# Second attention stage of an audio tower: the key-side mask moved from TensorE matmuls to GpSimd affine selects

## The chip, the cores and the metric

One core of one Trainium2 chip. The time is device microseconds (us) of one execution of the whole program; the kernel before was run three times, and one more execution was profiled.

## The reference

The program takes audio features `x` (4 batches, 128 channels, 750 steps) through five blocks, each added to a running `h` (4 x 750 x 256): a tokenizer with two exponential averages, a single-head attention, a 16-head causal attention with a dense and a mixture-of-experts feed-forward part, a 16-head **local** attention, and a quantised feed-forward part. The change lies in the fourth:

```python
idx = jnp.arange(Tx)
dist = idx[None, :] - idx[:, None]
allowed = (dist <= 0) & (dist >= -(w - 1))          # w = 128
scores = jnp.einsum('bhqd,bhkd->bhqk', q, k) / jnp.sqrt(jnp.float32(d))   # d = 16
scores = jnp.where(allowed[None, None], scores, -jnp.inf)
weights = jax.nn.softmax(scores, axis=-1)
out = jnp.einsum('bhqk,bhkd->bhqd', weights, v)
```

So a query attends to itself and the 127 keys before it.

## The kernel before, in words

`stage_heads` builds both 16-head stages: stage b (causal, `local=False`) and stage d (local, `local=True`). Time is cut into NT = 6 tiles of TT = 125 rows, the heads into GROUPS = 4 groups of HG = 4 heads. For each batch and group stage d makes two passes over the scores, in a pipeline over all engines.

**First pass** (step "first", 11 units a group). PE multiplies queries by keys (L984, up to 252 columns) and adds a mask by a matmul of the identity with a table of 0 and -1e30 (L987). DVE takes the negated maximum of each row from PSUM (L1418). After the last unit, "maxima" (L1431 to L1440) splits the maxima in three bf16 parts with five small DVE instructions, "turn" transposes them on PE (L1001) and copies them on DVE (L1447), and "max_in" writes them by three DMAs that ACT issues (L1148) into three more rows of `q_st`.

**Second pass** (step "second", N_SEC = 11 units a group). Now keys lie on the partitions: PE multiplies keys by queries with the maxima already subtracted (L1020), and adds the mask by a second matmul, identity by `mask_k` (L1024). For key tiles 0 to 4 there are two units each, a and b, of two heads x 252 queries (250 for tile 4): the tile's own 125 queries, and the 127 after them that still see a key of it. Tile 5 has one unit of four heads x 125. That is 24 score matmuls and 24 mask matmuls a group. The units alternate between two PSUM banks. ACT takes the exponential of each unit into `probs` (L1162), which has two buffers, one a key tile. The step "weigh" (L1043) then multiplies `probs` by the values, whose 17th column is 1 and gives the sum of the weights; no division comes before it. "weighed" copies the result out (DVE, L1454). Later "back", "oT" and "wo" (L1055, L1062, L1070) normalise and project the rows.

**The front of the next batch** runs in the same stretch: "norm", "uT", "qk", "v" (PE L160 to L162), rotary products on DVE (L1291), their sums on POOL (step "cut", L1201 and L1203, 750 columns each), and a split into three bf16 parts, of which the third is made by POOL (L1205, 1500 columns). In batch 0 POOL also rounds four pieces of the later weights (step "w8", L1215); it takes two powers a batch (steps "norm" and "final").

**The order of the work** is a list written by hand: every step of a batch has a position in units of one group, the list is sorted, and each engine goes through it in that one order, strictly. An engine that waits holds everything behind it. Within a group `weigh_group` sets the positions: the seconds of key tile j come before "weigh" of tile j-1, so PE has one tile of other work between asking for exponentials and using them:

```python
for k, (jj, h0, nh, n, c0) in enumerate(seconds):
    if jj == j:
        steps.append((at_col, ("second", (g, k))))
        at_col += nh * (n + TT)
if j >= 1:
    steps.append((at_col, ("weigh", (g, j - 1))))
```

PE's second unit waits for the exponential two units back (its bank); ACT's exponential of tile j waits for "weigh" of tile j-2 (its buffer).

## Time and profile before

| | |
|---|---|
| median of 3 runs | 1911.55 us (1911.25 to 1912.59) |
| the profiled execution | 1908.81 us, its span 1907.0 us |
| mean granted TensorE clock over the span | 0.868 |
| PE busy (matmuls) | 1471.0 us, 77% |
| DVE / ACT / POOL busy | 1140.2 (60%) / 692.1 (36%) / 309.2 us (16%) |
| PE time in the mask matmuls L1024 of stage d | 93.3 us, 384 instructions |
| stage d, from its first PE instruction | 1347.5 us on the span |

Busy time of overlapping instructions is counted once in an engine's total, but the time of each is its own from start to end; since matmuls are pipelined, the duration of one (278 ns) is longer than the distance between the starts of two. The second passes of the four batches run from about 1411.8 to 1781.6 us. Below, their 16 head groups are counted from 0, by the start of the first second unit of each: group 4 at 1511.6, 5 at 1549.9, 7 at 1594.9, 14 at 1759.5, 15 at 1772.2 us.

### The profile page before, as it was taken

How to read it: one execution, taken by the hardware profiler on the slowest of the kernel's cores; microseconds unless marked ns; L12 is line 12 of the kernel's file. 1: busy time of each engine (PE TensorE's matmuls, PEld its weight loads, DVE VectorE, ACT ScalarE, POOL GpSimd, SP SyncE). 2: the span in 40 equal slices, each digit the busy share in tenths (PEclk: the TensorE clock that was granted, in tenths of full speed). 3: DMA queues.
4: the chain of work that ended last, by engine and by line, in shares of the span. 5: the costliest groups of instructions: out<-in, count | busy, mean ns of one | idle time of the engine just before them, and what ended most of it. 6: DMA issues, size and time to landing. Idle time of an engine off the chain costs nothing. (4 is left out here: it accounts for less than half of the span.)

```text
span 1907.0 us, 32104 instructions
## 1 busy us (share of the span) xinstructions
PE 1471.0 (77%) x10886; PEld 1160.6 (61%) x10886; DVE 1140.2 (60%) x2529; ACT 692.1 (36%) x1404; POOL 309.2 (16%) x226
## 2 busy tenths in 40 slices
PE   1578784688978978887498998796268888889575
PEld 1467774455645646654387887685256766668435
DVE  2666643676676576673464443664566675767476
ACT  0122232254534434444354553332122423333275
POOL 1111003304004003200000004632302220200000
PEclk9688896798978978989699999898687988999878
DMA  2000003506117116110631333211256342230001
GB/s 94 1 1 1 0 1 99 156 14 192 27 36 201 28 34 194 58 33 2 212 122 64 101 102 85 80 33 41 86 121 191 84 125 74 85 99 16 3 0 65
DMA packets 102296, 141.11 MB, mean 74 GB/s; under 512 B 30285, under 2 KB 91062, under 8 KB 102134
## 3 DMA queue, kind: packets, MB, share of 16 engines
q1 hardware_dynamic: 86006, 120.79, 21.7%
q0 software_dynamic: 12672, 13.45, 2.6%
q10 hardware_dynamic: 3456, 4.77, 0.8%
q8 instruction: 94, 1.54, 0.3%
q14 instruction: 68, 0.56, 0.1%
HBM read 77.03 MB, written 61.27 MB: 73 GB/s over the span
## 5 line engine op out<-in xcount | busy, mean ns | idle before, releaser
L1162 ACT ACTIVATE b_probs<-b_ps 125x500 f32<-125x500 f32 (+1 forms) x352 | 187.2, 568 | 154.0 <-PE b_ps L1024 134.4
L1418 DVE TENSOR_REDUCE b_neg<-b_ps 125x1 f32<-125x500 f32 (+3 forms) x304 | 183.5, 644 | 74.5 <-PE b_ps L990 65.3
L984 PE MATMUL b_ps<-b_k_st,b_q_st 96*125 96x500 bf16 (+3 forms) x512 | 150.3, 338 | 46.8 <-DMA b_k_st<-scratch_stacks 20.5
L1162 ACT ACTIVATE d_probs<-d_ps 125x504 f32<-125x504 f32 (+1 forms) x176 | 100.4, 589 | 180.1 <-PE d_ps L1024 161.5
L1020 PE MATMUL b_ps<-b_q_st,b_k_st 99*125 99x500 bf16 (+3 forms) x512 | 146.7, 338 | 14.0 <-ACT b_probs L1162 11.7
L1418 DVE TENSOR_REDUCE d_neg<-d_ps 125x2 f32<-125x504 f32 (+2 forms) x176 | 115.2, 677 | 65.5 <-PE d_ps L987 59.9
L984 PE MATMUL d_ps<-d_k_st,d_q_st 96*125 96x252 bf16 (+2 forms) x384 | 100.7, 295 | 37.5 <-DMA d_k_st<-scratch_stacks 30.8
L984 PEld LDWEIGHTS b_ps<-b_k_st,b_q_st 96*125 96x125 bf16 x512 | 73.8, 149 | 88.1 <-DVE b_neg L1418 29.0
L1020 PE MATMUL d_ps<-d_q_st,d_k_st 99*125 99x252 bf16 (+2 forms) x384 | 95.5, 284 | 24.6 <-DMA d_q_st<-d_negT 12.7
L160 PE MATMUL c_ps<-c_hd,c_dw_hi 128*128 128x500 f32 x192 | 78.6, 410 | 40.5 <-DVE c_dw_lo L1949 20.5
L1020 PEld LDWEIGHTS b_ps<-b_q_st,b_k_st 99*125 99x125 bf16 x512 | 68.5, 146 | 57.7 <-ACT b_probs L1162 40.7
L1043 PE MATMUL b_ps<-b_probs,b_v_ext 125*32 125x238 f32 (+6 forms) x1408 | 99.8, 399 | 0.2
L987 PE MATMUL d_ps<-d_mask_q,identb 125*125 125x252 bf16 (+2 forms) x384 | 97.3, 286 | 0.0
L1024 PE MATMUL d_ps<-d_mask_k,identb 125*125 125x252 bf16 (+2 forms) x384 | 93.3, 278 | 0.0
L984 PEld LDWEIGHTS d_ps<-d_k_st,d_q_st 96*125 96x125 bf16 x384 | 57.2, 152 | 53.5 <-DMA d_k_st<-scratch_stacks 31.1
L1925 POOL DMA_INDIRECT c_rows<-scratch_slot_out,slot x48 | 62.3, 1298 | 163.4 <-DMA scratch_slot_out<-c_obufs 149.7
L160 PE MATMUL c_ps<-c_ew_hi,c_g_hi 128*128 x216 | 78.7, 364 | 5.3 <-DVE h L1942 3.6
L1024 PE MATMUL b_ps<-b_mask_k,identb 125*125 125x125 bf16 x384 | 81.8, 230 | 0.0
L161 PE MATMUL c_ps<-c_hd,c_dw_hi 128*128 128x500 f32 x192 | 77.9, 406 | 0.0
L1020 PEld LDWEIGHTS d_ps<-d_q_st,d_k_st 99*125 99x125 bf16 x384 | 55.0, 145 | 37.2 <-ACT d_probs L1162 15.5
L162 PE MATMUL c_ps<-c_hd,c_dw_lo 128*128 128x500 f32 x192 | 77.4, 403 | 0.0
L990 PE MATMUL b_ps<-b_mask_q,identb 125*125 125x125 bf16 x384 | 77.1, 234 | 0.0
(383 smaller groups left out, 4033.4 us busy)
## 6 DMA issues: line engine op xcount, KB each, us to landing
scratch_stacks<-b_part SPq DMA_DIRECT2D x48, 375.0 KB, 4.5
scratch_stacks<-d_part SPq DMA_DIRECT2D x48, 375.0 KB, 4.6
b_q_st<-scratch_stacks SPq DMA_DIRECT2D x16, 562.5 KB, 4.8
b_k_st<-scratch_stacks SPq DMA_DIRECT2D x16, 562.5 KB, 6.7
d_q_st<-scratch_stacks SPq DMA_DIRECT2D x16, 562.5 KB, 4.9
d_k_st<-scratch_stacks SPq DMA_DIRECT2D x16, 562.5 KB, 6.4
c_xrows<-scratch_slots SPq DMA_DIRECT2D x54, 128.0 KB, 2.0
c_ew_raw<-in_L_ffn_ew_dram SPq DMA_DIRECT2D x24, 256.0 KB, 6.7
```

The costliest lines, as they stand in the source:

```text
L160: eng.matmul(out, lhs[0], rhs[0], start=first, stop=False)
L161: eng.matmul(out, lhs[0], rhs[1], start=False, stop=False)
L162: return eng.matmul(out, lhs[1], rhs[0], start=False, stop=last)
L984: mm = pe.matmul(out, q_st[0:STACK, hh, i * TT:(i + 1) * TT], k_st[0:STACK, hh, k0:k0 + n], start=True, stop=True)
L987: mm = pe.matmul(out, identb[:TT, :TT], mask_q[:, mc:mc + n], start=False, stop=True, skip_group_check=True)
L990: mm = pe.matmul(out[:, n - TT:n], identb[:TT, :TT], mask_q[:], start=False, stop=True, skip_group_check=True)
L1020: mm = pe.matmul(out, k_st[0:ROWS, hh, j * TT:(j + 1) * TT], q_st[0:ROWS, hh, q0:q0 + n], start=True, stop=True)
L1024: mm = pe.matmul(out[:, 0:w], identb[:TT, :TT], mask_k[:, 0:w], start=False, stop=True, skip_group_check=True)
L1043: mm = pe.matmul(ps[32 * e:32 * e + 32, 4 + bank, a0 - s0:a1 - s0], v_ext[:, j, g * HG + e, :], probs[:, (g * NT + j) % 2, e, a0 - q0:a1 - ...
L1162: act.activation(dst, second_out(x, unit), ACT.Exp).then_inc(c["exp"].sem, 1)
L1418: dve.tensor_reduce(dst, ps[:TT, bank, 0:per * n].rearrange("p (m n) -> p m n", n=n), AX_X, ALU.max, negate=True).then_inc(free_sem(t, p), 1)
L1925: pool.indirect_dma_start(rows[k][:, i], None, scratch["slot_out"], bass.IndirectOffsetOnAxis(ap=slot[:, k, i:i + 1], axis=0))\
```

## The change

In stage d the second pass no longer issues the mask matmuls. POOL, once the exponential of a unit is there, sets the masked entries of `probs` to 0 in place: one affine select on the tile's own 125 columns (keep where query >= key), and one on the 127 columns after them (keep where query - key <= 127). "weigh" waits for POOL's new count `cut_off` instead of ACT's `exp`. The first pass keeps its masks, stage b stays as it was. POOL's third-part subtraction of the front is taken out of the step "cut" and put in a step "cut_rest", a quarter of a group later. The exponential is thus taken of unmasked scores minus the maximum over the allowed ones. (A hunk that counts `cut_off` and one that makes the semaphore `seen` are left out.)

```diff
@@ -750,6 +752,8 @@
             t0 = FRONT_AT + 0.36 - GROUPS + 0.35 * n
             steps_of_batch += over(t0, t0 + 0.30, [("qk", (n, ec, s)) for s in range(2) for ec in range(KC)])
             steps_of_batch += [(t0 + 0.33, ("cut", (n,)))]
+            if local:
+                steps_of_batch += [(t0 + 0.58, ("cut_rest", (n,)))]
@@ -1019,7 +1023,7 @@
                         q0 = j * TT + c0
                         mm = pe.matmul(out, k_st[0:ROWS, hh, j * TT:(j + 1) * TT], q_st[0:ROWS, hh, q0:q0 + n],
                                        start=True, stop=True)
-                        if c0 == 0:
+                        if c0 == 0 and not local:
                             w = min(mask_w, n)
                             mm = pe.matmul(out[:, 0:w], identb[:TT, :TT], mask_k[:, 0:w], start=False, stop=True,
                                            skip_group_check=True)
@@ -1028,7 +1032,7 @@
 
                     g, j = args
                     last = g * N_SEC + max(k for k, s in enumerate(seconds) if s[0] == j)
-                    pe.wait_ge(c["exp"].sem, at("exp", t, which, last + 1))
+                    pe.wait_ge(c["cut_off" if local else "exp"].sem, at("cut_off" if local else "exp", t, which, last + 1))
                     if g == 0:
                         pe.wait_ge(c["v"].sem, at("v", t, which, j // 2 + 1))
                     if j == 0 and (g >= 1 or not (isinstance(t, int) and t == 0)):
@@ -1201,6 +1205,11 @@
                         pool.tensor_tensor(rot[:, 0], prod[:, 0], prod[:, 1], ALU.subtract)\
                             .then_inc(c["rope_sum"].sem, 1)
                         pool.tensor_tensor(rot[:, 1], prod[:, 2], prod[:, 3], ALU.add).then_inc(c["rope_sum"].sem, 1)
+                    if not local:
+                        pool.wait_ge(c["part1"].sem, at("part1", t, which, n + 1))
+                        pool.tensor_tensor(part[2][:, n], rest[:], part[1][:, n], ALU.subtract).then_inc(c["part2"].sem, 1)
+                elif kind == "cut_rest":
+                    (n,) = args
                     pool.wait_ge(c["part1"].sem, at("part1", t, which, n + 1))
                     pool.tensor_tensor(part[2][:, n], rest[:], part[1][:, n], ALU.subtract).then_inc(c["part2"].sem, 1)
                 elif kind == "w8" and isinstance(t, int) and t == 0 and which == 0 and args[0] >= 3:
@@ -1214,6 +1223,21 @@
                         pool.wait_ge(q["w_shift"], k - 3)
                         pool.tensor_scalar(q["wq"][:, (k - 4) // 2, k % 2 * PIECE:(k % 2 + 1) * PIECE], q["raw"][:], -ROUND,
                                            None, ALU.add).then_inc(q["w_used"], 1)
+                elif kind == "second" and local:
+                    g, k = args
+                    j, h0, nh, n, c0 = seconds[k]
+                    x = g * N_SEC + k
+                    pool.wait_ge(c["exp"].sem, at("exp", t, which, x + 1))
+                    pool.sem_inc(seen, 1)
+                    own = probs[:, (g * NT + j) % 2, h0:h0 + nh, 0:TT]
+                    last = pool.affine_select(out=own, in_=own, compare_op=ALU.is_ge, fill=0.0, base=0,
+                                              pattern=[[0, nh], [1, TT]], channel_multiplier=-1)
+                    if n > TT:
+                        far = probs[:, (g * NT + j) % 2, h0:h0 + nh, TT:n]
+                        last = pool.affine_select(out=far, in_=far, compare_op=ALU.is_ge, fill=0.0,
+                                                  base=WINDOW - 1 - TT, pattern=[[0, nh], [-1, n - TT]],
+                                                  channel_multiplier=1)
+                    last.then_inc(c["cut_off"].sem, 1)
                 elif kind == "final":
                     pool.wait_ge(c["f_mv"].sem, at("f_mv", t, which))
                     pool.tensor_tensor(q["ve"][:], q["ve"][:], half[:], ALU.pow).then_inc(c["f_pow"].sem, 1)
```

PE, around key tiles 1 to 3 of a group with nothing else beside the first pass (stage d). Before:

```order
L984 MATMUL d_ps<-d_k_st,d_q_st 125x252
L987 MATMUL d_ps<-d_mask_q,identb 125x252
L1011 REGISTER_ALU
L1020 MATMUL d_ps<-d_q_st,d_k_st 125x252
L1024 MATMUL d_ps<-d_mask_k,identb 125x252
L1020 MATMUL d_ps<-d_q_st,d_k_st 125x252
L1024 MATMUL d_ps<-d_mask_k,identb 125x252
L1011 REGISTER_ALU
L1020 MATMUL d_ps<-d_q_st,d_k_st 125x252
L1024 MATMUL d_ps<-d_mask_k,identb 125x252
L1020 MATMUL d_ps<-d_q_st,d_k_st 125x252
L1024 MATMUL d_ps<-d_mask_k,identb 125x252
L1043 MATMUL d_ps<-d_probs,d_v_ext 32x252 x4
```

And the same place now:

```order
L988 MATMUL d_ps<-d_k_st,d_q_st 125x252
L991 MATMUL d_ps<-d_mask_q,identb 125x252
L1015 REGISTER_ALU
L1024 MATMUL d_ps<-d_q_st,d_k_st 125x252 x2
L1015 REGISTER_ALU
L1024 MATMUL d_ps<-d_q_st,d_k_st 125x252 x2
L1035 REGISTER_ALU
L1047 MATMUL d_ps<-d_probs,d_v_ext 32x252 x4
```

Between two "weigh" steps four matmuls are left of eight; everything else keeps its place, four lines further down in the file.

POOL, over the two front steps "cut" of the next batch, at the end of one group and the beginning of the next. Before:

```order
L1201 TENSOR_TENSOR d_rot<-d_prod 128x750
L1203 TENSOR_TENSOR d_rot<-d_prod 128x750
L1205 TENSOR_TENSOR d_part<-d_rest,d_part 128x1500
L1201 TENSOR_TENSOR d_rot<-d_prod 128x750
L1203 TENSOR_TENSOR d_rot<-d_prod 128x750
L1205 TENSOR_TENSOR d_part<-d_rest,d_part 128x1500
```

And now:

```order
L1205 TENSOR_TENSOR d_rot<-d_prod 128x750
L1207 TENSOR_TENSOR d_rot<-d_prod 128x750
L1233 AFFINE_SELECT d_probs<-d_probs 125x2x125
L1237 AFFINE_SELECT d_probs<-d_probs 125x2x125
L1233 AFFINE_SELECT d_probs<-d_probs 125x4x125
L1214 TENSOR_TENSOR d_part<-d_rest,d_part 128x1500
L1233 AFFINE_SELECT d_probs<-d_probs 125x2x125
L1237 AFFINE_SELECT d_probs<-d_probs 125x2x127
L1205 TENSOR_TENSOR d_rot<-d_prod 128x750
L1207 TENSOR_TENSOR d_rot<-d_prod 128x750
L1233 AFFINE_SELECT d_probs<-d_probs 125x2x125
L1237 AFFINE_SELECT d_probs<-d_probs 125x2x127
```

The selects stand between the long subtractions and sums, and wait behind them where they come due at the same time.

## Rows read from the trace of the kernel before

**Rows 1.** The page, part 1: each engine over the whole span.
```profile
PE 1471.0 (77%) x10886; PEld 1160.6 (61%) x10886; DVE 1140.2 (60%) x2529; ACT 692.1 (36%) x1404; POOL 309.2 (16%) x226
```

**Rows 2.** Busy time by stretch; each stretch is one head group of stage d.
```profile
core 0: us, PE busy (x) PEld busy (x) DVE busy (x) ACT busy (x) POOL busy (x), PEclk, DMA share, GB/s
...
1511.60:1549.90 38.30, 34.25 (x273) 28.46 (x272) 29.56 (x65) 11.35 (x21) 6.96 (x4) 0.91 0.19 62
1549.90:1578.40 28.50, 21.05 (x184) 15.34 (x181) 20.38 (x50) 8.38 (x14) 7.39 (x4) 0.84 0.58 163
...
1594.90:1617.00 22.10, 18.91 (x206) 15.48 (x202) 13.73 (x32) 8.25 (x17) 0.00 (x0) 1.00 0.37 95
...
1759.50:1772.20 12.70, 11.67 (x139) 8.65 (x140) 6.82 (x15) 6.28 (x11) 0.00 (x0) 1.00 0.01 3
1772.20:1784.80 12.60, 10.85 (x124) 7.49 (x125) 2.89 (x6) 6.05 (x12) 0.00 (x0) 0.99 0.01 1
```

**Rows 3.** The page, part 5: the second pass's mask matmuls of stage d.
```profile
L1024 PE MATMUL d_ps<-d_mask_k,identb 125*125 125x252 bf16 (+2 forms) x384 | 93.3, 278 | 0.0
```

**Rows 4.** PE in order of time through one head group: start us, us, instruction.
```profile
1594.94 0.32 PE L1020 MATMUL d_ps<-d_q_st,d_k_st 99*125 99x252 bf16 x1
...
1598.61 0.63 PE L1043 MATMUL d_ps<-d_probs,d_v_ext 125*32 125x252 f32 x8
...
1599.66 0.27 PE L1020 MATMUL d_ps<-d_q_st,d_k_st 99*125 99x252 bf16 x1
1599.77 0.27 PE L1024 MATMUL d_ps<-d_mask_k,identb 125*125 125x252 bf16 x1
1599.88 0.27 PE L1020 MATMUL d_ps<-d_q_st,d_k_st 99*125 99x252 bf16 x1
...
1600.63 0.63 PE L1043 MATMUL d_ps<-d_probs,d_v_ext 125*32 125x252 f32 x8
...
1602.22 0.63 PE L1043 MATMUL d_ps<-d_probs,d_v_ext 125*32 125x252 f32 x8
...
1609.28 0.39 PE L160 MATMUL d_ps<-d_w_hi,d_uT_hi 128*125 128x256 f32 x1
```

**Rows 5.** PE again, where the granted clock was the lower level.
```profile
1580.17 0.42 PE L1020 MATMUL d_ps<-d_q_st,d_k_st 99*125 99x252 bf16 x1
1580.38 0.42 PE L1024 MATMUL d_ps<-d_mask_k,identb 125*125 125x252 bf16 x1
```

**Rows 6.** ACT in order of time: the two exponentials of key tile 2.
```profile
1600.38 1.07 ACT L1162 ACTIVATE d_probs<-d_ps 125x504 f32<-125x504 f32 x2 [1.51 <-PE d_ps L1024]
```

**Rows 7.** Groups of POOL by line and shape: xcount, busy us, mean ns, idle before.
```profile
L1201 POOL TENSOR_TENSOR d_rot<-d_prod 128x750 f32<-128x750 f32 x8 | 12.1, 1517 | 94.1 <-DVE d_prod L1291 94.1
...
L1215 POOL TENSOR_SCALAR q_wq<-q_raw 128x1024 bf16<-128x1024 f32 x4 | 11.1, 2780 | 32.1 <-ACT q_raw L1138 32.1
...
L427 POOL MEMSET a_decay<- 128x750 f32 x1 | 0.7, 725 | 2.6 <-issue 2.6
...
L2314 POOL TENSOR_SCALAR_AFFINE_SELECT ident<-ident 128x128 f32<-128x128 f32 x1 | 0.3, 283 | 7.4 <-issue 7.4
...
L2312 POOL MEMSET ident<- 128x128 f32 x1 | 0.2, 205 | 0.3 <-POOLq L2383 0.3
```

**Rows 8.** DVE in order of time: the first maxima instruction in two groups, and the last.
```profile
1455.21 0.60 DVE L1431 TENSOR_TENSOR d_neg<-d_neg 125x4 f32<-125x4 f32 x1
...
1586.49 0.16 DVE L1431 TENSOR_TENSOR d_neg<-d_neg 125x4 f32<-125x4 f32 x1 [0.29 <-DVE d_neg L1418]
...
1587.33 0.18 DVE L1440 TENSOR_TENSOR d_neg_part<-d_neg_rest,d_neg_part 125x24 bf16<-125x24 f32 x1
```

**Rows 9.** POOL in order of time, around the first of those two.
```profile
1452.77 3.03 POOL L1205 TENSOR_TENSOR d_part<-d_rest,d_part 128x1500 bf16<-128x1500 f32 x1 [4.30 <-DVE d_part L1313]
```

**Rows 10.** PE in order of time: a turn, and the first work after the last weigh.
```profile
1588.33 0.38 PE L1001 MATMUL d_ps<-identb,d_neg_part 125*12 125x125 bf16 x4
...
1782.67 1.14 PE L1055 MATMUL d_ps<-ident,d_pv_sb 128*125 128x128 f32 x8 [1.06 <-DVE d_pv_sb L1454]
```

More of the change, by code:

```diff
@@ L704, in stage_heads @@
         set_const = m.sem(f"{L}_set_const")
+        if local:
+            seen = m.sem("d_seen")
         SENT_BATCH = 16 * 2 * NT
@@ L752, in stage_heads @@
             steps_of_batch += [(t0 + 0.33, ("cut", (n,)))]
+            if local:
+                steps_of_batch += [(t0 + 0.58, ("cut_rest", (n,)))]
         if not local:
@@ L776, in stage_heads @@
                      neg=GROUPS, neg_part=4 * GROUPS, negT=2 * GROUPS,
-                     neg_in=48 * GROUPS, sec_mm=GROUPS * N_SEC, exp=GROUPS * N_SEC, pv_mm=GROUPS * NT, pv_sb=GROUPS,
+                     neg_in=48 * GROUPS, sec_mm=GROUPS * N_SEC, exp=GROUPS * N_SEC, cut_off=GROUPS * N_SEC, pv_mm=GROUPS * NT, pv_sb=GROUPS,
                      rden=NT, o=NT, oT=NT, h=NT, r_max=1, r_sub=1, r_exp=1, r_sum=1, r_inv=1, r_prob=1, top_v=NT,
```

## Prediction

> **What bounds the kernel now.** I read the engine totals first: PE is busy 77% of the span, POOL 16% [rows 1]. Averages hide stages, so next the stretches of stage d. In group 7 PE is busy 18.91 of 22.10 us; group 14 has 11.67 of 12.70; groups 4 and 5, which carry the next batch's front and the last batch's rows, 34.25 of 38.30 and 21.05 of 28.50 [rows 2]. PE is the bound in most of the stage, with short waits; POOL does nothing at all in groups 7, 14 and 15, and about 7 us in 4 and 5. ACT has 8.25 of 22.10 us, DVE 13.73. So PE columns taken away are worth their time, if what replaces them is ready in PE's order.
>
> **What is removed.** 384 mask matmuls, 93.3 us by their own durations [rows 3]. That sum overstates: starts lie 0.11 us apart at the full granted clock (1599.66, 1599.77, 1599.88) [rows 4] and 0.21 at the lower level [rows 5]. A group has 20 masks of 250 or 252 columns and 4 of 125, which I take at half: 20 x 0.11 + 4 x 0.055 = 2.42 us, and 16 groups 38.7 us. The granted clock in these rows is between 0.84 and 1.00 [rows 2]; at a mean of 0.92 it is 38.7/0.92 = 42 us. This is the most the change can give. Their weight loads go too, and cost nothing: at 0.11 us a step they lie under the matmuls.
>
> **What is added.** POOL gets 21 affine selects a group (two for each of ten units, one for tile 5), 336 in all. The trace has one on 128 columns, 0.283 us [rows 7]. How it grows to 250 is not shown, so it is bounded by POOL's other operations [rows 7]. Lowest: memset, 0.205 us at 128 and 0.725 at 750, is 0.84 ns a column, giving 0.283 + 122 x 0.00084 = 0.39 us. Highest within reason: strict proportion, 0.283 x 250/128 = 0.55 us (the two-tensor operations show it, 1.517 us for 750 columns [rows 7] and 3.03 for 1500 [rows 9]). Beyond that stands the one-input tensor_scalar, 2.78 us for 1024, 2.7 ns a column, which would be 0.68 us; but the select at 128 is already below that rate (0.35). Where a select lies between the two I take 0.43 us, nearer to memset, since it too streams one tensor. With 0.06 us for the semaphore a unit of two selects is **u = 0.92 us**; the bounds are u = 0.78 and 1.2, the far end 1.45.
>
> The Trainium skill (GPSIMD Engine Reference, Performance pitfalls for Q7 kernels) gives compare-and-select bodies 1.03 cycles an element if unrolled and 2.03 if not; at the 1.2 GHz of its Specifications section, added to the 283 ns, these would be estimated at 0.39 and 0.49 us, and no row here tells which.
>
> **The new chain in a group.** Take group 7 from its first second unit (0) to its last weigh (14.34 us later, 1594.94 to 1609.28), all at the full clock, PE never idle [rows 2, 4]. Without masks it has 11.92. Unit starts without any stall would be: a0 0, b0 0.71, a1 1.37, b1 2.03, weigh 0 2.79, a2 3.84, b2 4.06, weigh 1 4.37, a3 4.93, b3 5.20, weigh 2 5.52, a4 6.28, b4 7.36, weigh 3 8.11, weigh 4 10.37 (measured starts, such as 3.67 for weigh 0, 5.69 and 7.28 for the next two [rows 4], minus 0.22 for each unit before them). ACT starts its exponential 0.50 us after a unit's start (in the rows 0.72: 1599.66 to 1600.38, less two masks) and needs 0.59, or 0.48 for the second of a pair (1.07 for two) [rows 6]. POOL starts 0.1 later and PE 0.1 after POOL; both hops are estimates.
> - Tile 0: exponential done 1.09, POOL 1.19 to 2.11 and, with b0, to 3.03. Weigh 0 at 3.13 in place of 2.79: **0.34 lost**.
> - Tile 1: POOL goes on to 4.87. Weigh 1 at 4.97 in place of 4.37 + 0.34: **0.26 lost**.
> - Tile 2: a2 at 4.18, exponential done 5.27, POOL 5.37 to 7.21. Weigh 2 at 7.31 in place of 5.52 + 0.60: **1.19 lost**. Here PE has only b2, weigh 1, a3 and b3 to do meanwhile.
> - Tiles 3 to 5: first-pass units lie between; POOL is done with tile 3 at 9.05 and tile 4 at 11.26, PE comes at 9.90 and 12.16. Nothing lost.
>
> So 1.79 of 2.42 us go back as waits and the group gains **0.6 us**. By the same steps u = 0.78 gives 1.2 us gained, u = 1.2 loses 0.5 (0.90 + 0.82 + 1.25 in waits), u = 1.07 is the break-even, and at 1.45 POOL itself is the bound: 1.19 + 10 u + 1.2 + 0.4 = 17.3 us, 3.0 lost. Loads of the queue decide, not averages: at u = 0.92 POOL works 10 of 13.7 us.
>
> **The 16 groups.**
> - 7 and 11, the same make: 0.6 each, **1.2**.
> - 6 and 10 begin at the lower clock, where a mask costs 0.21 (group 6 shows it [rows 5]) and PE gives POOL time; only the wait at tile 2 stays: 1.5 each, **3.0**.
> - 2 and 3 begin at the lower clock too, but hold the later weights' pieces, 2.78 us each on POOL in front of selects [rows 7]: 1.0 each, **2.0**.
> - 12 and 13, with the last batch's rows between the tiles: 2.1 and 1.2, **3.3**.
> - 14 and 15 have little or no first pass. POOL's 10 x 0.92 + 0.8 + 1.19 + 0.45 = 11.6 us bounds both. 14 takes 12.7 now [rows 2], 15 about 9.4, from 1772.2 to the end of the last weigh at 1782.67 - 1.06 [rows 10]: +1.1 and -2.2, **-1.1**.
> - 0, 4 and 8 are long (38.3 us for six tiles, 6 a tile [rows 2]): PE has more than u to do between asking and using. Masks 2.42/0.91 = 2.7, less 0.5 for selects behind the rotary sums (two of 1.517 us on POOL [rows 7]): 2.2 each, **6.6**.
> - 1, 5 and 9 hold POOL's other sums, the 3.03 us subtraction in the middle of tile 2, and the power of "final", for which POOL also waits on DVE: 2.7 less 1.5, 1.2 each, **3.6**.
>
> Sum 18.6 us, less 1.5 for the shared-port waits below: **17 us**. The moved subtraction costs nothing where it lands: the split's DMAs need it only for first-pass units over a group (12 us or more) later; in the old place POOL would have waited 4.3 us [rows 9] with selects behind it. In the lead-in of batch 0 it changes no order. So the profiled execution goes from 1908.81 to about 1891.8, and the median, 2.7 higher, from 1911.55 to **1894.5 us**.
>
> **The rivals.**
> - *Selects are dear.* At u = 1.2 the sums become about -0.5 x 2 (7, 11), +0.6 (6, 10), 0 (2, 3), +1.5 (12, 13), 12.7 and 9.4 against 15.0 each: -7.9 (14, 15), +5.1 and +1.2: about -1, 1912. From there on it is slower: at u = 1.45, with 3 us lost in each plain group and 13 in 14 and 15 together, about -31, 1942. For it: an affine select has to form an index for each column, and POOL's only measured one-input arithmetic has 2.7 ns a column. Against it: 283 ns at 128 columns. It decides above u = 1.2, a select of 0.57 us.
> - *POOL and DVE shut each other out.* The first maxima instruction usually takes 0.16 us, but once 0.60, and that one ended (1455.81) just when POOL's two-input subtraction did (1455.80) [rows 8, 9]. With POOL busy three quarters of a group, each of the five maxima instructions could wait a select, 5 x 0.43 = 2.1 us before the turn, which in the rows starts 0.8 us after the last of them (1587.51 to 1588.33) [rows 8, 10]; 1.3 x 11 groups takes 14 of the 17 us: 1908. Against it: PE's own new wait at tile 2 lies before the turn and covers most of it, so I count 1.5 us. The Trainium skill (SBUF — State Buffer, Who interferes with whom) says that a DVE instruction with two SBUF inputs, or in a two-port mode, and a GpSimd one that reads SBUF exclude each other for a whole instruction; by that rule the row above is no accident, and this rival is the cost of it.
> - *POOL keeps up everywhere.* If uneven tiles even out, the full 42 us come: 1870. Against it: tile 2 loses 1.2 us even at u = 0.78.
>
> **How the numbers follow.** About 0.2% (3.8 us) can be told from no change. Forecast, u between 0.78 and 1.07: 1883 (29 us: 0.6 more in each group and in 14 and 15 about 1.5) to 1904, chance 0.60. Nearly all gained: 0.06. Port waits: 0.14, half of it within 3.8 us. Dear selects: 0.20, of which 0.13 is slower by over 0.2%. A range from 1879 to 1914 leaves out under 2 in 10. Faster 0.73, same 0.11, slower 0.16.
>
> **What would show it.** No L1024 mask rows; 336 selects with a mean near 0.45 us; PE waiting on POOL at L1047, mostly in key tile 2, about 1.2 us each; group 7 at about 13.7 us for what took 14.34; group 15 longer. Wrong if the mean select is over 0.57 us, if L1431 to L1440 grow to the length of a select and PE waits at the turn, or if PE's granted clock falls in the groups that are now at 1.00, since a mask-free PE has more gaps.

## The result and the profile after: 1.3% slower

The changed kernel takes **1935.45 us** (median of 4 runs, 1931.18 to 1939.18) against 1911.4 us for the kernel before beside it (4 runs, 1906.62 to 1912.59): ratio 1.013, 95% interval 1.0103 to 1.0157. I had predicted 1894.5 us and a range of 1879 to 1914. Run again later, unedited (`after_again`), it had 1.0103 (1.008 to 1.0125), a loss of some 20 us. The medians of the kernel before moved between 1903 and 1911 us from one set of runs to the next, so the sums of cost below go by the ratios to the kernel run beside each.

The profiled execution took 1935.68 us, its span is 1933.8. Its engine totals (page, part 1), for [rows 1]:

```profile
PE 1454.3 (75%) x10502; PEld 1134.8 (59%) x10502; DVE 1150.4 (59%) x2529; ACT 691.1 (36%) x1404; POOL 448.3 (23%) x562
```

PE lost 384 matmuls but only 16.7 us of busy time. Where the time came from is read by stretches. First the busy time of the 16 head groups together, of before and of after (start and end, length, then busy us of each engine, granted clock, DMA):

```profile
1411.80:1781.60 369.80, 325.59 (x3044) 258.04 (x3042) 247.60 (x543) 131.22 (x234) 56.07 (x30) 0.91 0.31 88
```
```profile
1426.10:1809.70 383.60, 300.50 (x2660) 222.35 (x2657) 257.78 (x542) 130.78 (x234) 194.44 (x366) 0.86 0.30 85
```

The groups got 13.8 us longer. PE's busy time fell by 25.1 us, not by 38.7, and its idle time rose from 44.2 to 83.1 us. Since the granted clock has two levels, its mean gives the time at the lower one: (1 - 0.91) x 2 x 369.8 = 67 us before and (1 - 0.86) x 2 x 383.6 = 107 us after ("half-clock time" below; 65 and 109 counted from the records). Of the 26.8 us between the two spans 14.1 lie in stages a and b:

```profile
26.90:934.80 907.90, 688.49 (x5230) 510.94 (x5230) 561.66 (x1303) 320.48 (x653) 145.63 (x105) 0.84 0.22 62
```
```profile
25.70:947.70 922.00, 698.23 (x5230) 519.61 (x5231) 562.08 (x1303) 320.59 (x653) 145.72 (x105) 0.83 0.22 61
```

The code of these stages is the same in both, with 5230 matmuls each. In `after_again` the same stretch took 909.3 us, and 905 to 917 in the other experiments. It differs from execution to execution (half-clock time in it is 284 us before, 318 after and 293 in `after_again`); I don't count it to the change. Stage d alone, from its first PE instruction to the first of the stage behind it, took 464.6 us before, 479.1 after and 479.2 in `after_again`. (Before's profiled execution was itself a long one in stage d: its groups 0 to 3 took 99.8 us, and 94.2, 94.3 and 96.9 in three kernels below that have the same code there. That is how 14.5 us of stage d and a ratio worth 20 go together. Group 1 alone took 23.5 us in before and 19.5 to 20.4 in those three.)

**The selects themselves are as priced.** Groups of POOL by line and shape:

```profile
L1233 POOL TENSOR_SCALAR_AFFINE_SELECT d_probs<-d_probs 125x250 f32<-125x250 f32 x160 | 72.1, 450 | 128.8 <-ACT d_probs L1166 128.8
...
L1237 POOL TENSOR_SCALAR_AFFINE_SELECT d_probs<-d_probs 125x254 f32<-125x254 f32 x128 | 54.9, 429 | 0.0
...
L1233 POOL TENSOR_SCALAR_AFFINE_SELECT d_probs<-d_probs 125x500 f32<-125x500 f32 x16 | 10.2, 636 | 18.7 <-ACT d_probs L1166 18.7
```

0.43 us was predicted for one of 250 columns; the median is 0.41, and starts lie 0.36 apart. The shapes shown and 32 of L1237 with 250 columns make 336. The wait at key tile 2 of a plain group is there too, shorter than the 1.19 us worked out (PE in order of time):

```profile
1627.59 0.63 PE L1047 MATMUL d_ps<-d_probs,d_v_ext 125*32 125x252 f32 x8 [0.74 <-POOL d_probs L1237]
```

Group by group (us, from the first second unit of one to that of the next; the last ends with its last weigh; the stretches shown in profile lines may end 0.1 us sooner; groups 0 to 3 are the first batch, and so on), with some of the experiments:

| group | 0 | 1 | 2 | 3 | 4 | 5 | 6 | 7 | 8 | 9 | 10 | 11 | 12 | 13 | 14 | 15 | sum |
|---|---|---|---|---|---|---|---|---|---|---|---|---|---|---|---|---|---|
| before | 32.3 | 23.5 | 20.4 | 23.6 | 38.2 | 28.6 | 16.5 | 22.1 | 40.2 | 28.5 | 15.8 | 18.7 | 20.9 | 18.3 | 12.7 | 9.5 | 369.8 |
| after | 31.9 | 29.6 | 27.4 | 25.2 | 37.7 | 29.9 | 13.1 | 17.5 | 44.4 | 30.5 | 13.1 | 17.5 | 19.2 | 21.7 | 12.4 | 12.5 | 383.6 |
| no_mask | 30.6 | 23.8 | 18.7 | 22.2 | 36.7 | 28.4 | 14.5 | 16.6 | 44.5 | 28.2 | 13.8 | 16.6 | 18.9 | 18.2 | 11.0 | 11.7 | 354.4 |
| no_reload | 32.8 | 29.0 | 19.2 | 27.6 | 37.0 | 30.7 | 13.2 | 17.5 | 44.7 | 30.6 | 13.2 | 17.5 | 19.2 | 21.7 | 12.4 | 12.7 | 379.1 |
| early_par | 31.8 | 27.3 | 18.9 | 25.4 | 37.7 | 29.9 | 13.1 | 17.5 | 44.3 | 30.7 | 13.1 | 17.5 | 19.2 | 21.7 | 12.4 | 12.7 | 373.3 |
| back_half | 31.2 | 20.4 | 21.7 | 20.9 | 39.4 | 28.2 | 14.6 | 17.5 | 43.7 | 28.6 | 15.3 | 17.5 | 20.9 | 18.3 | 12.7 | 9.5 | 360.4 |

Groups 6, 7, 10, 11 and 12, in which POOL has nothing else to do, got shorter (how much of that is their own comes with `back_half`). What was lost is in 1, 2, 3, 5, 8, 9, 13 and 15. The largest single wait is in group 2, on POOL in order of time:

```profile
1483.38 0.64 POOL L1233 TENSOR_SCALAR_AFFINE_SELECT d_probs<-d_probs 125x500 f32<-125x500 f32 x1 [2.52 <-ACT d_probs L1166]
1490.76 0.72 POOL L1220 PARTITION_ALL_REDUCE q_top<-q_peak  x2 [6.74 <-ACT d_probs L1166]
...
1496.86 0.41 POOL L1237 TENSOR_SCALAR_AFFINE_SELECT d_probs<-d_probs 125x254 f32<-125x254 f32 x1
1504.39 2.80 POOL L1224 TENSOR_SCALAR q_wq<-q_raw 128x1024 bf16<-128x1024 f32 x1 [7.12 <-issue]
```
```profile
1508.72 1.07 PE L1047 MATMUL d_ps<-d_probs,d_v_ext 125*32 125x137 f32 x16 [8.27 <-POOL d_probs L1237]
```

The step "w8" has POOL take a maximum over all partitions (L1220) for the scale of the later weights. An instruction that changes POOL's configuration (MODIFY_POOL_CONFIG, not counted as busy) stands before the maximum, at 1483.97, and before the next ordinary arithmetic, at 1497.29; each time POOL does nothing for 6.8 and 7.1 us, and selects wait behind both. (The row of 6.74 us names ACT; ACT had long been done.) The 12 selects between the two have no such gap in front of them. Before, both gaps lay in waits for DVE and ACT (9.49 us before L1211, 12.73 before L1215), with nobody behind them.

### The profile page after: what moved, and what is told of

It reads as the page before. It is cut to its first block and busy times, and to the rows that moved or that the text cites. A ratio compares the mean times of both kernels' runs of the same rounds, so it can differ in the third digit from the quotient of the medians.

```text
span 1933.8 us, 31982 instructions
## 1 busy us (share of the span) xinstructions
PE 1454.3 (75%) x10502; PEld 1134.8 (59%) x10502; DVE 1150.4 (59%) x2529; ACT 691.1 (36%) x1404; POOL 448.3 (23%) x562
## 3 DMA queue, kind: packets, MB, share of 16 engines
q1 hardware_dynamic: 86006, 120.79, 21.7%
## 5 line engine op out<-in xcount | busy, mean ns | idle before, releaser
L988 PE MATMUL d_ps<-d_k_st,d_q_st 96*125 96x252 bf16 (+2 forms) x384 | 104.4, 303 | 43.4 <-DMA d_k_st<-scratch_stacks 31.2
L1233 POOL TENSOR_SCALAR_AFFINE_SELECT d_probs<-d_probs 125x250 f32<-125x250 f32 (+1 forms) x176 | 82.2, 467 | 147.5 <-ACT d_probs L1166 147.5
L160 PE MATMUL c_ps<-c_hd,c_dw_hi 128*128 128x500 f32 x192 | 78.7, 410 | 40.9 <-DMA c_hd<-scratch_hdT 20.9
L1047 PE MATMUL b_ps<-b_probs,b_v_ext 125*32 125x238 f32 (+6 forms) x1408 | 101.6, 404 | 0.2
L1949 POOL DMA_INDIRECT c_rows<-scratch_slot_out,slot x48 | 62.3, 1297 | 163.6 <-DMA scratch_slot_out<-c_obufs 149.8
L1047 PE MATMUL d_ps<-d_probs,d_v_ext 125*32 125x252 f32 (+5 forms) x1024 | 67.1, 360 | 42.1 <-POOL d_probs L1237 38.4
L1024 PE MATMUL d_ps<-d_q_st,d_k_st 99*125 99x252 bf16 (+2 forms) x384 | 74.1, 296 | 14.2 <-ACT d_probs L1166 11.8
```

The costliest lines, as they stand in the source:

```text
L160: eng.matmul(out, lhs[0], rhs[0], start=first, stop=False)
L988: mm = pe.matmul(out, q_st[0:STACK, hh, i * TT:(i + 1) * TT], k_st[0:STACK, hh, k0:k0 + n], start=True, stop=True)
L1024: mm = pe.matmul(out, k_st[0:ROWS, hh, j * TT:(j + 1) * TT], q_st[0:ROWS, hh, q0:q0 + n], start=True, stop=True)
L1047: mm = pe.matmul(ps[32 * e:32 * e + 32, 4 + bank, a0 - s0:a1 - s0], v_ext[:, j, g * HG + e, :], probs[:, (g * NT + j) % 2, e, a0 - q0:a1 - ...
L1233: last = pool.affine_select(out=own, in_=own, compare_op=ALU.is_ge, fill=0.0, base=0, pattern=[[0, nh], [1, TT]], channel_multiplier=-1)
```

## The experiments

The ratio is to the kernel before, run beside each on the same chip.

| kernel | median us | ratio, 95% interval |
|---|---|---|
| no_mask | 1891.26 | 0.9928 [0.9907, 0.9949] |
| both | 1931.01 | 1.0149 [1.0108, 1.019] |
| beside | 1926.86 | 1.0131 [1.0091, 1.0171] |
| rest_old | 1923.77 | 1.0113 [1.0069, 1.0158] |
| after_again | 1923.72 | 1.0103 [1.008, 1.0125] |
| no_reload | 1919.57 | 1.0085 [1.0057, 1.0112] |
| early_par | 1914.12 | 1.0051 [1.003, 1.0071] |
| early_both | 1918.02 | 1.0078 [1.0049, 1.0107] |
| filled | 1914.8 | 1.0055 [1.0029, 1.0081] |
| front_half | 1907.32 | 1.0003 [0.999, 1.0016] |
| back_half | 1901.3 | 0.9976 [0.9961, 0.9991] |
| picked | 1901.63 | 0.9998 [0.998, 1.0016] |

**no_mask: what the masks are worth.** The second pass has no mask at all, neither on PE nor on POOL.

```diff
-                    pe.wait_ge(c["cut_off" if local else "exp"].sem, at("cut_off" if local else "exp", t, which, last + 1))
+                    pe.wait_ge(c["exp"].sem, at("exp", t, which, last + 1))
...
-                    own = probs[:, (g * NT + j) % 2, h0:h0 + nh, 0:TT]
-                    last = pool.affine_select(out=own, in_=own, compare_op=ALU.is_ge, fill=0.0, base=0,
-                                              pattern=[[0, nh], [1, TT]], channel_multiplier=-1)
...
```

> The changed kernel without its selects (so stage d masks nothing in the second pass, and the weights of keys that are not allowed stay in the sums); weigh waits for the exponential as before. If only POOL's place in the chain costs time, the 16 head groups lose their whole mask time: about 42 us less than before, near 1869 us. If a PE with fewer columns is granted the lower clock more often, part of that is given back with no POOL work at all: half-clock time in the groups' stretch rises above the 65 us of the kernel before, and the time is 1880 us or more.

Measured: 14.6 us faster (0.9928; the interval is 10 to 18 us), not 42. The stretch of the groups, and in it group 7 and group 15:

```profile
1407.00:1761.30 354.30, 292.66 (x2660) 218.43 (x2658) 245.91 (x543) 130.61 (x234) 56.04 (x30) 0.89 0.32 92
1582.00:1598.50 16.50, 16.45 (x182) 12.98 (x179) 10.99 (x21) 7.57 (x15) 0.00 (x0) 1.00 0.49 128
...
1749.80:1761.30 11.50, 11.24 (x88) 5.68 (x88) 0.80 (x1) 5.95 (x11) 0.00 (x0) 0.50 0.01 1
```

PE's busy time is 32.9 us lower than before and not 38.7, its idle time 17.4 higher: that leaves 15.5 us in the groups. Half-clock time is 80 us, where before has 65, as the expectation had it for the clock, but waits take the larger part. Group 7 has the full effect (16.6 for the 18.7 us that the same group takes with masks where it does not wait). Groups 1, 5, 9 and 13 gain nothing: 23.8, 28.4, 28.2, 18.2. Group 8 is 4.3 longer: a wait at the batch boundary that stood before it, at the end of group 7 (3.2 us), comes later and longer. PE in before, then in `no_mask`:

```profile
1617.03 0.36 PE L1020 MATMUL d_ps<-d_q_st,d_k_st 99*125 99x252 bf16 x1 [3.22 <-issue]
```
```profile
1606.83 0.47 PE L986 MATMUL d_ps<-d_k_st,d_q_st 96*125 96x252 bf16 x1 [5.32 <-DVE d_neg L1425]
```

And group 15 runs wholly at the lower level of the clock. It has 24 matmuls fewer than before and no select, PE hardly waits in it (11.24 of 11.50 us), and it takes 2 us more than before's 9.5: here the clock alone costs time. So the ceiling of the prediction was nearly three times too high (two to four by the interval), before any select.

**both: selects beside masks.** After, with the mask matmuls back.

```diff
-                        if c0 == 0 and not local:
+                        if c0 == 0:
```

> The changed kernel with the mask matmuls put back: PE has all its old columns and still waits for POOL's selects, which now find entries that are already 0. If the loss is the chain through POOL (waits at weigh), it costs that chain in full: groups of the plain kind lose 1.8 us each and those with POOL's long operations more, 30 to 50 us over before, 1940 to 1960 us. If the loss is the clock of a PE with fewer columns, this kernel keeps the clock up and is hardly slower than before, under 1925 us.

```profile
1409.80:1805.20 395.40, 332.25 (x3044) 264.28 (x3042) 253.19 (x543) 131.56 (x234) 196.80 (x366) 0.89 0.29 83
```

It lies between the two expectations (1940 to 1960 for the chain, under 1925 for the clock). Against before this has the selects' waits in full: 23 us more in stage d (487.6). Against after it has 38.7 us of matmuls more, and takes 8.5 us longer there: PE's idle time is 63.2 instead of 83.1 us, and half-clock time 89 instead of 109 (121 in `after_again`).

**beside: selects nobody waits for.** Masks on PE as before (read from the table `mask_q`); POOL does two selects a unit, from a table to `mask_k`, which nobody reads any more; the second is not shown.

```diff
...
+                    pool.affine_select(out=mask_k[:, 0:2 * TT], in_=cos[:TT, 0:2 * TT], compare_op=ALU.is_ge, fill=0.0,
+                                       base=0, pattern=[[1, 2 * TT]], channel_multiplier=-1)\
+                        .then_inc(c["cut_off"].sem, 1)
...
-                        if c0 == 0 and not local:
+                        if c0 == 0:
...
```

> Masks on PE as before, and two selects of 250 columns a unit on POOL whose result nobody uses (input a constant table, output the unused mask_k table, in bf16); weigh waits for the exponential. If POOL and DVE keep each other out, or if POOL's rotary sums and subtractions come late behind selects, this alone costs time: 5 to 15 us over before. If only the wait of weigh matters, it is within 4 us of before.

```profile
1465.00:1499.30 34.30, 19.60 (x166) 14.47 (x166) 11.33 (x24) 8.35 (x13) 14.50 (x30) 0.66 0.48 121
```
```profile
1475.68 0.72 POOL L1220 PARTITION_ALL_REDUCE q_top<-q_peak  x2 [8.66 <-issue]
...
1489.99 2.80 POOL L1224 TENSOR_SCALAR q_wq<-q_raw 128x1024 bf16<-128x1024 f32 x1 [7.16 <-issue]
```

It is as slow as after, and slower than the 5 to 15 us expected. Group 2 alone has 34.3 us for 20.4, although no matmul waits for a select: POOL is late with L1224, ACT waits for that before it takes the next weights, and PE waits for the exponential behind it (6.81 and 7.89 us). In plain groups the selects cost nothing: 22.2, 18.7, 20.9, 12.7 and 9.5 us in groups 7, 11, 12, 14, 15, before's to 0.1 us; groups 5 and 9 have 32.7 and 31.3 for 28.6 and 28.5. This also tests the **port rival**. Two of its signs are there: in after, a select of 1.47 us beside DVE's two-input L1335, and the second cast among the five maxima instructions (L1438 before) 604 ns in place of 178:

```profile
1584.93 1.47 POOL L1233 TENSOR_SCALAR_AFFINE_SELECT d_probs<-d_probs 125x250 f32<-125x250 f32 x1 [2.13 <-ACT d_probs L1166]
```
```profile
L1462 DVE CAST d_neg_part<-d_neg_rest 125x24 bf16<-125x24 f32 x16 | 9.7, 604 | 0.6
```

That is 0.43 us once a group. In `beside`, where the last of the five, L1464, has 548 ns and L1462 246, the plain groups show no cost at all. The Trainium skill (SBUF — State Buffer, Who interferes with whom) says that a copy or cast of DVE can enter a two-port mode and then excludes GpSimd, and that a DVE instruction with two SBUF inputs contends with a GpSimd one that reads. By that rule, the rows agree.

**rest_old: the moved subtraction.** After, with POOL's third-part subtraction back in "cut".

```diff
-            if local:
-                steps_of_batch += [(t0 + 0.58, ("cut_rest", (n,)))]
```

> The changed kernel with POOL's third-part subtraction back in the step cut. I held that in its old place POOL waits 4.3 us for DVE and ACT with selects behind it, twice in three batches: 5 to 15 us slower than the changed kernel. If the moved step is what hurts (it now stands in the middle of key tile 2), this is faster than the changed kernel.

Stage d took 479.5 us against 479.2: no difference, where I expected 5 to 15 us. Groups 4, 5, 8 and 9 have 38.5, 30.6, 44.5 and 30.6.

**no_reload and early_par: POOL's configuration.** `no_reload` replaces the maximum over partitions by a product with 1 on POOL, so that the weights' scales are per partition and no configuration changes; `early_par` keeps the maximum and moves pieces 0 to 3 of "w8" into the lead-in of batch 0, ahead of all selects. `after_again` is the changed kernel beside them.

```diff
-                            pool.partition_all_reduce(q["top"][:, w:w + 1], q["peak"][:, w:w + 1], P,
-                                                      bass.bass_isa.ReduceOp.max).then_inc(q["w_step"], 1)
+                            pool.tensor_scalar(q["top"][:, w:w + 1], q["peak"][:, w:w + 1], 1.0, None,
+                                               ALU.mult).then_inc(q["w_step"], 1)
```
```diff
...
+            steps_of_batch += [(at_ - GROUPS, (name, (k,))) for k, pair in enumerate(
+                ((0.03, 0.65), (0.66, 1.03), (1.035, 1.34), (1.35, 2.5))) for at_, name in zip(pair, ("w8_in", "w8"))]
...
```

> The changed kernel itself, unedited. In its profiled run the two stages ahead of the change, whose code is the same, took 922 us from first matmul to first matmul against 908 before, and 905 to 907 in my four experiments, with as much more half-clock time. If that belongs to the build, this run shows 920 or more again and 1.013 times before; if it is drawn anew by each run, the stages come out near 907 and the ratio near 1.007.

> The changed kernel with POOL's two maxima over all partitions of the later weights replaced by multiplications by 1 on POOL (so the weight scales of the last stage are those of each partition, not the common ones). In the changed kernel POOL stands still for 6.8 and 7.1 us at two pool-configuration instructions around those maxima, with selects queued behind. If that is what makes head groups 1 and 2 longer (29.6 and 27.4 us against 23.5 and 20.4), they come out near 24 and 20 and the time falls by 10 to 13 us against the changed kernel run beside it. If the cause is the 2.8 us roundings and the wait for ACT, it falls by under 4.

> The changed kernel with the first four weight pieces (loads, DVE maxima, and POOL's maxima over partitions) moved to the lead-in of the first batch, where POOL has nothing to do. Same theory as the run without the configuration waits: 10 to 13 us less than the changed kernel. Rival: the four loads of 512 KB land among the 9 MB of stacks and make the first score matmul later than its present 31 us wait, which takes some of it back.

Stage d: 479.2 us in `after_again`, 472.3 in `no_reload`, 469.3 in `early_par`; medians 1923.7, 1919.6, 1914.1. The configuration costs 7 to 10 us of stage d, all in groups 1 to 3; 10 to 13 were expected. By the ratios `early_par` is clear of `after_again`, but the intervals of `no_reload` and `after_again` overlap. The rival of `early_par`, loads that come late, left no clear mark: from the stage's first PE instruction to group 0 it has 65.9 us, the changed kernel 63.5 and 65.6 in its two profiled executions. With POOL never configured in between, L1224 in `no_reload` waits 1.49 us for its data and not 7.12:

```profile
1474.08 0.42 POOL L1220 TENSOR_SCALAR q_top<-q_peak 128x1 f32<-128x1 f32 x2 [1.76 <-DVE q_peak L1519]
...
1485.45 2.80 POOL L1224 TENSOR_SCALAR q_wq<-q_raw 128x1024 bf16<-128x1024 f32 x1 [1.49 <-ACT q_raw L1142]
```

**early_both: the power of "final".** POOL waits 3.60 us for DVE with selects behind it, and PE then 3.77:

```profile
1599.48 1.37 POOL L1243 TENSOR_TENSOR q_ve<-q_ve,d_half 125x6 f32<-125x6 f32 x1 [3.60 <-DVE q_ve L1506]
```
```profile
1602.36 0.64 PE L1047 MATMUL d_ps<-d_probs,d_v_ext 125*32 125x137 f32 x16 [3.77 <-POOL d_probs L1237]
```

`early_par` with the power a quarter of a group later:

```diff
-            steps_of_batch += [(GROUPS + ROWS_OUT_BY + 0.01, ("final", ()))]
+            steps_of_batch += [(GROUPS + ROWS_OUT_BY + 0.01, ("final", ())), (GROUPS + ROWS_OUT_BY + 0.26, ("pow", ()))]
...
```

> As early_par, and the power of the step final moved a quarter of a group after the sums that it needs. In the changed kernel POOL waits 3.6 us there for DVE and PE then waits 3.8, 3.8 and 3.1 us for selects, in groups 5, 9 and 13. If that queueing is real cost, 6 to 10 us less than early_par; if DVE's sums bound those groups anyhow (leaving the masks out gained nothing in groups 5 and 9), under 3.

The wait went and nothing came of it (1918.0; stage d 469.7 against 469.3). Only group 13, which has no next batch's front beside it, gained (21.7 to 17.7; its clock stayed up too). Groups 5, 6, 9 and 10 got longer by 1.8, 1.6, 1.0 and 2.1. After group 5 PE waited for the maxima's DMA, which ends a chain on DVE, as it does in before (4.44 us):

```profile
1584.22 0.68 PE L1027 MATMUL d_ps<-d_q_st,d_k_st 99*125 99x252 bf16 x2 [4.63 <-DMA d_q_st<-d_negT]
```

**filled: is PE's work free where it waits?** `early_par` with the 24 mask matmuls back in groups 1, 5, 9 and 13, beside the selects.

```diff
-                        if c0 == 0 and not local:
+                        if c0 == 0 and (g == 1 or not local):
```

> early_par with the 24 mask matmuls put back on PE in the second head group of each batch (groups 1, 5, 9, 13), beside the selects that mask there too: PE gets 2.4 us more work a group, by the starts at the full granted clock, and nothing else changes. Theory (where PE waits long, the lower granted clock costs more than the work taken away): groups 1, 5, 9 have 20.5, 10.2 and 17.1 us at half clock in early_par; with the masks back this falls by 5 us or more in each, and the groups stay as long or get shorter (27.3, 29.9, 30.7 go to 24 to 27, 28.5 to 30, 29 to 30.5). Rival (these groups are bound by waits for other engines and the clock only fills the idle time): half-clock time stays or falls, but the lengths stay within 1 us. Second rival (PE bound at either clock): each group gets 2.4 us longer, 5 if the clock stays low.

Groups 1, 5, 9 and 13 in `early_par`, then in `filled`:

```profile
1448.60:1475.90 27.30, 18.58 (x144) 12.75 (x141) 13.46 (x24) 7.50 (x12) 15.68 (x24) 0.62 0.49 144
1557.90:1587.80 29.90, 20.15 (x160) 13.98 (x158) 22.74 (x49) 8.26 (x14) 17.05 (x25) 0.83 0.45 137
1662.80:1693.40 30.60, 21.87 (x160) 15.08 (x158) 22.73 (x49) 8.26 (x14) 17.05 (x25) 0.72 0.44 136
1743.30:1765.00 21.70, 17.54 (x160) 12.69 (x158) 16.73 (x47) 7.03 (x13) 9.42 (x22) 0.84 0.01 2
```
```profile
1447.90:1475.70 27.80, 19.85 (x169) 14.82 (x167) 14.45 (x24) 7.72 (x12) 15.69 (x24) 0.75 0.48 147
1557.30:1585.60 28.30, 20.89 (x185) 15.51 (x183) 21.09 (x50) 8.26 (x14) 17.06 (x25) 0.88 0.48 142
1663.00:1691.50 28.50, 20.94 (x185) 15.57 (x184) 21.14 (x50) 8.26 (x14) 17.06 (x25) 0.88 0.46 142
1742.80:1762.40 19.60, 17.60 (x184) 13.59 (x182) 16.52 (x47) 7.03 (x13) 9.47 (x22) 1.00 0.01 3
```

Each group has 24 or 25 matmuls more; in 9 and 13 PE's busy time is the same or lower, because the clock stays up (0.72 to 0.88, 0.84 to 1.00). The four groups with those right after them take 164.8 us against 167.1, all 16 groups 371.8 against 373.3, the median 1914.8 against 1914.1. So 9.7 us of PE work cost nothing, to within some 6 us by the two ratios. That shows that the masks of these groups were free. Both the waits for other engines (rival) and the clock (theory) pay for them, and the lengths do not say in what shares: groups 1, 5, 9 and 13 changed by +0.5, -1.6, -2.2 and -2.1 us, and some of it came back in the groups after 5 and 9. Half-clock time fell by 6.8 us in group 1, 3.4 in 5 and 10.3 in 9; the theory's 5 us in each did not all come.

**back_half, front_half, picked: selects only in some groups.** In `back_half` they replace masks in groups 6, 7, 10, 11, in `front_half` in 4, 5, 8, 9, in `picked` in those of `back_half` and 12 and 14; elsewhere the masks stay on PE. The edit of `back_half`, and what `picked` has for it (`front_half` has groups 0 and 1 for 2 and 3):

```diff
+        def by_pool(t, which, g):
+            return local and g in (2, 3) and not (isinstance(t, int) and t + which in (0, B - 1))
...
-                        if c0 == 0 and not local:
+                        if c0 == 0 and not by_pool(t, which, g):
```
```diff
-            return local and g in (2, 3) and not (isinstance(t, int) and t + which in (0, B - 1))
+            places = (0, 2) if isinstance(t, int) and t == B - 1 else () if isinstance(t, int) else (2, 3)
+            return places.index(g) + 1 if local and g in places else 0
```

> Selects in place of masks only in head groups 6, 7, 10 and 11 (third and fourth of the two middle batches), where nothing but the first pass runs beside; the kernel before everywhere else. Theory (the selects pay where POOL is free, PE is the bound, and no configuration of POOL comes in): groups 6, 7, 10, 11 take 13.1, 17.5, 13.1, 17.5 us as in the changed kernel, where before has 16.5, 22.1, 15.8, 18.7: -11.9 us; some 4 us come back in group 8, whose front waits for DVE work that does not come earlier; the time falls by 5 to 10 us against before, to about 1896 to 1900. Rival (the granted clock gives it back): the stretch of the 16 groups has over 90 us at half clock where before had 65, groups elsewhere are longer, and the time is within 3 us of before. Second rival (the gain in group 6 was only work that group 5 had done): group 6 stays above 15 us and the gain is under 4.

> The complement within the middle batches: selects only in head groups 4, 5, 8 and 9, beside the next batch's front; masks on PE everywhere else. Theory: POOL's sums, subtraction and power stand in front of selects and the front, not PE, sets these groups, so nothing is gained: 4 and 5 about 37.5 and 30, 8 and 9 about 40 to 41 and 30.5 where before has 38.2, 28.6, 40.2, 28.5; 1 to 4 us slower than before. If group 8's 44.4 us in the changed kernel came from its own selects, it is at 44 here with masks still in group 7, and the time is 7 us up; if it came from group 7 ending earlier (a wait that only moved), it stays near 40. Rival (clock): half-clock time of the 16 groups rises by over 20 us.

> back_half with two more groups by selects in the last batch: its first (12) and third (14), where POOL is free too; masks on PE in all others. Theory: 12 goes from 20.9 to 19.2 us and 14 from 12.7 to 12.4, 6, 7, 10, 11 as in back_half; ratio to before near 0.9966 (0.9976 of back_half less 2 us), between 0.995 and 0.9985. Rival (the half-clock time that followed every group with waits on POOL comes here too, in 13 or 15): 13 and 15 get longer than 18.3 and 9.5 us and the ratio is 0.9976 or above.

`back_half`, then `front_half`, over all groups:

```profile
1412.20:1772.70 360.50, 310.23 (x2948) 241.42 (x2946) 248.73 (x543) 130.97 (x234) 88.44 (x114) 0.93 0.31 90
```
```profile
1420.50:1786.60 366.10, 313.69 (x2947) 244.37 (x2945) 255.13 (x543) 130.98 (x234) 95.67 (x114) 0.91 0.31 89
```

`back_half` is 0.24% faster than before, about 4.6 us, just short of the 5 to 10 expected. Of the 9.4 us by which its groups are shorter than before's, 5.6 lie in groups 0 to 3, which it does not change; groups 4 to 11 together took 204.8 us for 208.6. `front_half` gained nothing. Its groups 4 to 11 took 210.5 us, 5.7 more than `back_half`'s, in the same number of matmuls. Its groups 6 and 10 have their masks and took 14.3 us each, for 16.5 and 15.8 in before, behind groups 5 and 9 that got longer (29.9 and 30.7). So 3.7 of the 6.1 us by which 6 and 10 are shorter in the changed kernel is time that the group ahead of each took over; with selects in them and masks in 5 and 9 (`back_half`) they gained 2.4, at 14.6 and 15.3 and not the 13.1 expected. Group 8 had 44.9 us in `front_half`, which by the test set for it speaks for the group's own selects. But group 7, with its masks, took 18.7 there and had no wait at its end, so the test could not tell. `back_half` can: group 8 has 43.7, with masks and no selects of its own. Its extra 4 us are the wait that moved. This needs only group 7 without its own 3.2 us wait; the two groups together take 62.3 us before, 61.2 in `back_half`, 61.1 in `no_mask`. In `picked` groups 12 and 14 came to 19.2 and 12.4 us as expected, but group 15, whose code is before's, went from 9.5 to 10.6 with its clock down, and the ratio is 0.9998, as the rival had it:

```profile
1765.20:1775.80 10.60, 10.52 (x116) 6.84 (x112) 0.94 (x1) 6.16 (x11) 0.00 (x0) 0.84 0.01 2
```

PE waits 0.1 us in it and 0.3 in before's: 3.4 us at the lower level cost 1.1 us. The two intervals overlap. `back_half` is the fastest of the versions with all masks, but by so little that I would not rely on it.

## Why the prediction was wrong

By its own steps, gain in the groups, predicted and measured (profiled executions, us):

| groups | predicted | measured |
|---|---|---|
| 7, 11 | 1.2 | 5.8 |
| 6, 10 | 3.0 | 6.1 |
| 2, 3 | 2.0 | -8.6 |
| 12, 13 | 3.3 | -1.7 |
| 14, 15 | -1.1 | -2.7 |
| 0, 4, 8 | 6.6 | -3.3 |
| 1, 5, 9 | 3.6 | -9.4 |
| sum | 18.6 | -13.8 |

Before's execution is long in group 1, so the loss in it is nearer 9 to 10 us than the 6.1 that the row of 1, 5 and 9 holds.

- **Right: the cost of a select, and the chain in a plain group.** A unit is 0.77 us (I took 0.92), the wait at tile 2 0.74 (1.19). Against an undisturbed 18.7 us groups 7 and 11 gained 1.2 each, the value worked out for u = 0.78. That this bound fits is in part luck: by its own formula the lowest select, 0.39 us, gives 0.84, and the 0.06 us for the semaphore in it is shown by no run (the second select of a unit starts 0.36 us after the first, and the unit ends 0.41 later). The 5.8 of the table holds the 3.2 us wait that moved to group 8. So the rival *selects are dear* fell, though the result lay on its side. Groups 6 and 10 were about right too: 3.0 predicted, 2.4 of their own (`back_half`). The moved subtraction was right at nothing, but so is its old place (`rest_old`), where 4.3 us of waiting had been feared.
- **Wrong: "This is the most the change can give", 42 us.** `no_mask` gives 14.6. I multiplied a distance between starts by a number of matmuls, as if PE were the bound in all 16 groups, with PE's 34.25 of 38.30 and 21.05 of 28.50 us in [rows 2] in front of me. In groups 1, 5, 9 and 13 it is not (`no_mask`, `filled`), and a boundary wait of 3 to 5 us gives back what the group before it gains.
- **Wrong: the divisor 0.92.** I took the clock as given by the code before. Half-clock time rose from 65 to 109 and 121 us, and PE's busy time fell by 25.1 us for 38.7 us of work taken away; 13.6 us went there. That it could fall stood in the last sentence, with no price and no chance. Part of it is not the selects': `no_mask`, with no select on POOL, loses 5.8 of the 38.7 in the same way, some 4.6 of it in group 15.
- **Wrong: "2 and 3: 1.0 each".** I counted the 2.78 us pieces of "w8" and not the maximum before them, whose 6.8 and 7.1 us of configuration read as waits for DVE and ACT. 7 to 10 us (`no_reload`, `early_par`). It was to be found: an idle time that ends on another engine may hide a second cause. The Trainium skill (GPSIMD Engine Reference, Instruction dispatch) puts the first call of a newly loaded kernel after MODIFY_POOL_CONFIG at about 6 us with no visible instruction. By that page the trace agrees with 6.8 us, and shows that the way back to ordinary arithmetic costs it again, 7.1.
- **Wrong: "1, 5 and 9: 1.2 each".** The wait for DVE behind "final" was priced at 1.5 us for POOL, and is 3.1 to 3.8 for PE in each of groups 5, 9 and 13. Taking it away gave no time (`early_both`), so mending this number would not have mended the sum; the groups' bound is a chain of DVE and the maxima's DMA.
- **Wrong: "0, 4 and 8: 2.2 each".** They changed by +0.4, +0.5 and -4.2. Without any select (`no_mask`) it is +1.7, +1.5 and -4.3: PE's waits for DVE and the one at the batch boundary hold them, so of the 2.7 us of masks in each at most 1.7 was there to gain.
- **Wrong in kind: 14 and 15**, -1.1, are -2.7. That POOL, at 11.6 us, "bounds both" does not hold: with the measured unit that formula gives 10.1, and the groups take 12.4 and 12.5. In 14 the last exponential comes behind ACT's three DMA issues for the next group (1.83 us), with the select and the weigh behind it. In 15 PE is busy 10.91 of 12.50 us and at the lower level for most of it, POOL waits for ACT and ACT for PE; `no_mask` has 11.7 us there without a select.

```profile
1784.80:1797.20 12.40, 9.50 (x118) 6.14 (x114) 6.69 (x14) 6.25 (x11) 7.98 (x21) 1.00 0.01 3
1797.20:1809.70 12.50, 10.91 (x92) 5.25 (x88) 0.94 (x1) 5.95 (x11) 8.03 (x21) 0.59 0.00 1
```

- **The port rival** is visible in single instructions and not in the time.

The sum, by ratios times 1904 us: the masks' removal alone gives 14 us (`no_mask`, 0.9928), the change loses 20 (`after_again`, 1.0103), so the selects' chain costs 33 to 34 us, where I had 25 (42 less 17). Some 10 of them are the configuration (`early_par`, 1.0051). The other 23 to 24 are waits on selects (38.4 us of PE's idle time at L1047 in after, 29.8 in `no_reload`, 20 waits each) and the lower clock that comes with them. In PE's own account of the groups, 13.6 of the 38.7 us taken away came back as longer matmuls and 38.9 as idle time, which makes the 13.8 lost. That is bookkeeping, since a slower PE also uses up idle time. Where PE is the bound the clock does cost time (group 15: 2 us in `no_mask`, 1.1 in `picked`); over all groups its share stays open, since no run held the clock fixed.

## What to carry to other kernels

Before pricing work taken off an engine, ask stretch by stretch whether that engine's last wait ends it; where it doesn't, the work was free, and taking it away buys idle time and, on TensorE, a lower clock. The ceiling is best measured by leaving the work out altogether: one run here gives 14.6 us (10 to 18) where the sum of durations said 42. An engine that enters a dependent chain brings all its own old waits with it, also those that never showed because nobody stood behind them.

## What the runs showed of the hardware

- Going to a reduction over partitions on POOL and back costs 6.8 and 7.1 us of idle POOL, shown only as an unnamed gap (7.12, 7.16 and 8.66 us "issue", or the name of an engine long done). In `both` the way there took 6.2 us. Affine selects ran right behind the reduction with no such gap.
- An affine select in place on 125 partitions takes 0.41 us for 250 columns of float32 and 0.64 for 500; starts follow each other at 0.36.
- PE's granted clock fell after a group in which PE had less to do: 0.50 over the last group of `no_mask`, 0.59 over that of after (0.99 before [rows 2]). In the group ahead of it PE was busy 9.4 of 11.0 and 9.50 of 12.40 us, before 11.67 of 12.70. The clock was higher in group 13 of `filled` when 24 matmuls that the result does not need were put back (0.84 to 1.00), and the group was 2.1 us shorter.
